# Gate transposes of the scatter moved into the last two steps of the experts stage

### What does this kernel compute?

```python
h = tok(x)                                   # (64, 49, 256)
h = h + attn(layernorm(h))
X = layernorm(h)
logits = sigmoid(einsum('bth,eh->bte', X, Wr))
topk_vals, topk_I = top_k(logits.transpose(0, 2, 1), 6)
...                                          # Q, K, V of each expert, rope, scores, softmax A
AV = einsum('bekm,bemd->bekd', A, V) * topk_vals[..., None]
Xpre = einsum('bekj,eji->beki', AV, Wo)
out = zeros.at[batch, idx_flat].add(Xpre)    # scatter back to the token rows
return h + out
```

### Which lines change?

Routing's `chosen_gate` is turned in steps 8 and 9 of the experts stage: 8 groups (`turn_gates(0)` to `(7)`) of 4 transposes each. They go into the two halves of `p_qk`, which holds the queries and keys until step 7. The 8 fillers of step 8 are taken out. Even groups are copied to SBUF by DVE, odd ones by ACT, all into one tile `gates` of 96 x 3136 that lives on into the scatter. The scatter's own gate transposes, the ACT copies of them and the two waits for them are gone; the 3 fillers at its head stay.

```diff
@@ build_experts, TensorE
+            def turn_gates(q):
+                wait(pe, a_rest, E)
+                wait(pe, d_rope, 2 * E)
+                if q % 2:
+                    wait(pe, a_g, q // 2)
+                else:
+                    wait(pe, d_g, q // 2)
+                for k in range(QUAD):
+                    u = q * QUAD + k
+                    last = nc.tensor.transpose(p_qk[0:ES, q % 2 * 512 + k * TOK:q % 2 * 512 + (k + 1) * TOK],
+                                               chosen_gate[0:TOK, u * ES:(u + 1) * ES], ident[0:TOK, 0:TOK])
+                last.then_inc(m_g, 1)
+
             def step(t, j):
                 if exists(t, E):
                     queries_keys(t, j)
+                if t == E:
+                    turn_gates(0)
+                    turn_gates(1)
                 if exists(t - 2, E):
                     transpose_attention(t - 2)
                 if exists(t - 1, E):
                     scores(t - 1, 1 - j)
+                if t == E + 1:
+                    turn_gates(4)
                 if exists(t - 2, E):
                     attend(t - 2)
                 if exists(t, E):
                     values_turned(t, j)
+                if t == E + 1:
+                    turn_gates(5)
                 if exists(t - 2, E):
                     project(t - 2)
                 if exists(t, E):
                     values(t)
                 if t == E:
-                    keep_clock_up(nc, consts, p_qk, 8)
+                    turn_gates(2)
+                    turn_gates(3)
+                if t == E + 1:
+                    turn_gates(6)
+                    turn_gates(7)
@@ build_experts
+        def turned_gates(copy, q):
+            return copy(gates[:, q * QUAD * TOK:(q + 1) * QUAD * TOK],
+                        p_qk[0:ES, q % 2 * 512:q % 2 * 512 + QUAD * TOK])
@@ build_experts, ScalarE
             def step(t, j):
+                if t == E:
+                    wait(act, m_g, 2)
+                    turned_gates(nc.scalar.copy, 1).then_inc(a_g, 1)
+                if t == E + 1:
+                    wait(act, m_g, 4)
+                    turned_gates(nc.scalar.copy, 3).then_inc(a_g, 1)
...
                     nc.scalar.copy(avT[:], p_av[:, 0:NS]).then_inc(a_av, 1)
+                if t == E + 1:
+                    wait(act, m_g, 6)
+                    turned_gates(nc.scalar.copy, 5).then_inc(a_g, 1)
...
             run(act, step)
+            wait(act, m_g, 8)
+            turned_gates(nc.scalar.copy, 7).then_inc(a_g, 1)
@@ build_experts, VectorE
             def step(t, j):
+                if t == E:
+                    wait(dve, m_g, 1)
+                    turned_gates(nc.vector.tensor_copy, 0).then_inc(d_g, 1)
...
             run(dve, step)
+            for q in (2, 4, 6):
+                wait(dve, m_g, q + 1)
+                turned_gates(nc.vector.tensor_copy, q).then_inc(d_g, 1)
@@ build_scatter, TensorE (turn_gates and its PSUM banks removed)
             def scatter(u):
                 wait(pe, c_back, u + 1)
-                wait(pe, c_gates, u // QUAD + 1)
                 wait(pe, c_fin, u - 2)
-                nc.tensor.matmul(p_f[u % 3][0:TOK, 0:D], gates[u // QUAD % 2][:, u % QUAD * TOK:(u % QUAD + 1) * TOK],
+                nc.tensor.matmul(p_f[u % 3][0:TOK, 0:D], gates[:, u * TOK:(u + 1) * TOK],
                                  back[u % 3][:], start=True, stop=True).then_inc(c_mm, 1)
 
             keep_clock_up(nc, consts, p_f[0], 3)
-            turn_gates(0)
             for u in range(PAIRS + 2):
                 if u < PAIRS:
                     turn_rows(u)
-                    if u % QUAD == 2 and u // QUAD + 1 < NQ:
-                        turn_gates(u // QUAD + 1)
@@ build_scatter, ScalarE
-                if u % QUAD == 0:
-                    q = u // QUAD
-                    wait(act, c_g, q + 1)
-                    wait(act, c_mm, (q - 1) * QUAD)
-                    nc.scalar.copy(gates[q % 2][:], p_g[q % 2][0:ES, 0:QUAD * TOK]).then_inc(c_gates, 1)
```

More of the change, by code:

```diff
@@ L36 @@
 NS = PAIRS * PS
+ES = E * PS
 GROUP = 8
@@ L988, in load_expert_out, with build_experts @@
     sp.dma_start(weights.out[e % 4][:], io["L0_ffn_Wo"][e]).then_inc(weights.out_in[e % 4], 16)
-def build_experts(nc, io, consts, weights, slot_parts, slot_angles, slot_out):
+def build_experts(nc, io, consts, weights, slot_parts, slot_angles, slot_out, chosen_gate, gates):
     with ExitStack() as ctx:
@@ L1024, in build_experts @@
         g_s = sem("g_s")
+        m_g, a_g, d_g = sem("m_g"), sem("a_g"), sem("d_g")
         block = ctx.enter_context(nc.Block())
@@ L1227, in _, with build_scatter @@
                                         ALU.add).then_inc(g_s, 1)
-def build_scatter(nc, io, consts, h_all, slot_out, chosen_gate):
+def build_scatter(nc, io, consts, h_all, slot_out, gates):
     with ExitStack() as ctx:
@@ L1237, in bank @@
             return ctx.enter_context(nc.psum_tensor(name, [P, 512], F32))
-        ES = E * PS
         back = [ctx.enter_context(nc.sbuf_tensor(f"back{j}", [ES, D], F32)) for j in range(3)]
-        gates = [ctx.enter_context(nc.sbuf_tensor(f"gates{j}", [ES, QUAD * TOK], F32)) for j in range(2)]
         final = [ctx.enter_context(nc.sbuf_tensor(f"final{j}", [TOK, QUAD * D], F32)) for j in range(3)]
         p_t = [bank(f"p_t{j}") for j in range(3)]
-        p_g = [bank(f"p_gt{j}") for j in range(2)]
         p_f = [bank(f"p_f{j}") for j in range(3)]
         c_out = [sem(f"c_out{j}") for j in range(3)]
-        c_T, c_back, c_mm, c_fin, c_g, c_gates = (
-            sem(n) for n in ("c_T", "c_back", "c_mm", "c_fin", "c_g", "c_gates"))
+        c_T, c_back, c_mm, c_fin = (sem(n) for n in ("c_T", "c_back", "c_mm", "c_fin"))
         block = ctx.enter_context(nc.Block())
@@ L1261, in _ @@
             ident = consts[:, C_ID:C_ID + P]
[L1263 to L1269, removed]
             def turn_rows(u):
@@ L1333, in build @@
         slot_out = xn2_all
-        build_experts(nc, io, consts, weights, slot_parts, slot_angles, slot_out)
-        build_scatter(nc, io, consts, h_all, slot_out, chosen_gate)
+        gates = ctx.enter_context(nc.sbuf_tensor("gates_turned", [ES, PAIRS * TOK], F32))
+        build_experts(nc, io, consts, weights, slot_parts, slot_angles, slot_out, chosen_gate, gates)
+        build_scatter(nc, io, consts, h_all, slot_out, gates)
 def constants():
```

### Where does the old version spend its time?

The page is one execution under the profiler, slowest core; times in us unless marked ns, Lnnn a source line. Parts: engine busy times, 40 slices in busy tenths (PEclk is TensorE's granted clock), DMA queues, the critical chain, the costliest instruction groups (busy, mean ns, idle before and its releaser), DMA issues. The chain is left out here.

```text
span 450.0 us, 12242 instructions
## 1 busy us (share of the span) xinstructions
PE 400.3 (89%) x4646; PEld 350.6 (78%) x4646; DVE 300.8 (67%) x676; ACT 217.9 (48%) x567; POOL 266.5 (59%) x247
## 2 busy tenths in 40 slices
PE   3896689999999999999999978887499889998796
PEld 3896678898889889888888867666398778997684
DVE  2775467686687688578677768586386576765154
ACT  3433444545546536626735635644103347664463
POOL 8675348869879888978978855534214264541000
PEclk9998699999999999999999999999799999999999
DMA  8431011111211211111110000000200212200044
GB/s 237 181 87 49 2 28 45 39 30 28 56 30 28 56 28 31 33 51 28 30 28 1 4 1 2 4 1 2 76 20 0 77 53 68 76 12 1 0 144 143
DMA packets 10951, 20.41 MB, mean 45 GB/s; under 512 B 1152, under 2 KB 5632, under 8 KB 10896
## 3 DMA queue, kind: packets, MB, share of 16 engines
q1 hardware_dynamic: 10896, 19.64, 14.7%
HBM read 16.43 MB, written 3.21 MB: 44 GB/s over the span
## 5 line engine op out<-in xcount | busy, mean ns | idle before, releaser
L523 ACT COPY probsT<-p_pT 128x392 f32<-128x392 f32 x64 | 28.0, 489 | 70.3 <-PE p_pT L279 70.3
L701 POOL TENSOR_TENSOR patch_lo<-patches,patch_hi 128x588 fp32r<-128x588 f32 x22 | 32.3, 1467 | 27.2 <-ACT patch_hi L459 27.2
L646 DVE TENSOR_REDUCE row_max<-p_s 128x16 f32<-128x784 f32 x32 | 31.2, 974 | 25.2 <-PE p_s L261 25.2
L738 POOL TENSOR_SCALAR xn<-h_all,moments,rstd 98x256 f32<-98x256 f32 x32 | 39.8, 1243 | 3.3
L771 POOL TENSOR_SCALAR xn_all<-h_all,moments,rstd 98x256 f32<-98x256 f32 x32 | 39.4, 1231 | 3.3
L338 PE MATMUL p_s<-w_tok_hi,patch_hi 128*98 128x256 f32 x192 | 31.4, 301 | 7.1 <-ACT w_tok_hi L489 7.1
L475 ACT COPY v_blocks<-p_s 49x128 f32<-49x128 f32 x128 | 33.4, 261 | 8.4 <-PE p_s L316 5.6
L530 ACT ACTIVATE probs<-scores 128x392 f32<-128x392 f32 x64 | 30.9, 532 | 10.6 <-DVE scores L651 10.6
L768 POOL TENSOR_TENSOR rstd<-var_eps,minus_half 98x1 f32<-98x1 f32 x32 | 18.2, 570 | 28.4 <-DVE var_eps L677 28.4
L279 PE MATMUL p_pT<-consts,probs 128*128 128x128 f32 x256 | 35.0, 280 | 0.0
L279 PEld LDWEIGHTS p_pT<-consts,probs 128*128 128x128 f32 x256 | 27.4, 141 | 9.3 <-issue 9.2
(11 more groups left out here) (164 smaller groups left out, 1091.8 us busy)
## 6 DMA issues: line engine op xcount, KB each, us to landing
patches<-in_patchesT SPq DMA_DIRECT2D x27, 294.0 KB, 2.7
out_rows<-final SPq DMA_DIRECT2D x8, 392.0 KB
w_e<-in_L_ffn_Wqkv SPq DMA_DIRECT2D x8, 384.0 KB, 3.2
k_blocks<-in_patchesT SPq DMA_DIRECT2D x5, 294.0 KB, 7.7
wo_e<-in_L_ffn_Wo SPq DMA_DIRECT2D x8, 128.0 KB, 2.5
k_blocks<-in_L_tok_W SPq DMA_DIRECT2D x2, 384.0 KB, 4.8
k_blocks<-in_L_attn_w_qkv SPq DMA_DIRECT2D x1, 768.0 KB, 9.2
consts<-in_consts SPq DMA_DIRECT2D x1, 344.0 KB, 8.8
```

The lines of the kernel that those rows point to most:

```text
L646: nc.vector.tensor_reduce(row_max[:], view(p_s, 0, P, 0, [[512, STRIPS], [T, SH], [1, T]]), AX, ALU.max).then_inc(dve_max, 1)
L701: nc.gpsimd.tensor_tensor(patch_parts[u % 2][1][:], raw_patches(u), patch_parts[u % 2][0][:].bitcast(F32), ALU.subtract).then_inc(pool_plo, 1)
L738: nc.gpsimd.tensor_scalar(xn[u % 2][0:TOK, :], h_all[0:TOK, u * D:(u + 1) * D], moments[0:TOK, 0:1], rstd[0:TOK, 0:1], ALU.subtract, ALU.m ...
```

### What were the times without the change?

| | us |
|---|---|
| median of 3 runs (lowest, highest) | 452.83 (451.35, 452.91) |
| the profiled execution's own time | 451.82 |
| its span in the profile | 450.0 |
| PE busy, share of the span | 400.3, 89% |
| ACT busy | 217.9, 48% |
| DVE busy | 300.8, 67% |
| mean granted TensorE clock, share of full | 0.977 |

### What happened to the run time?

Faster: a run takes 0.79% less time than it did.

| | before | changed |
|---|---|---|
| median of the first comparison (6 runs each) | 452.08 us | 448.08 us |
| lowest to highest | 450.58 to 452.91 | 447.19 to 449.64 |
| profiled execution: its time, its span | 451.82, 450.0 | 447.19, 445.3 |

The ratio is 0.9921, 95% interval 0.9896 to 0.9946. The changed kernel is faster, by 0.5 to 1.0%.

The account below looks back on a forecast made before the run. The prediction took PE alone to bound the scatter, with ACT and DVE following. It summed 2.7 us there and 0.25 us net in the drain to about 3.0 us: 452.83 - 3.0 = 449.8 us, range 448.7 to 450.9.

Parts of the forecast that it names:

- Forecast for the scatter: Scatter stage: waits run over PE alone; removing eight gate transpose groups of 0.34 us from the path gives 2.7 us.
- The output DMAs: Scatter: output DMAs use about two fifths of their engines and should follow the quicker pace.
- groups 0 and 1: Experts' drain: about 0.7 us of PE fits into its 1.10 us wait for normalised attention before 409.90.
- The copy of the last attention: End of step 8: ACT's attention copy, behind group 3's, starts near 415.7 instead of 416.45, giving 0.75 us.
- The last group's copy: Block's end: ACT copies group 7 after the last output copies, 0.48 us that everything waits for.
- the drain's net: Experts' drain: 0.75 us from the earlier attention copy less 0.5 us for group 7's copy, 0.25 us gained.
- The way to the other side: Clock falls in the drain without fillers, returns within the scatter: 5 us more, end near 455; unlikely, slower 0.03.
- The sum of the terms: Whole kernel: 2.7 us from the scatter plus 0.25 us net from the drain, about 3.0 us gained.
- the last step of the sum: Whole kernel: 452.83 us before less 3.0 us gives 449.8 us, 0.7% faster.

### Why the time fell, and where the forecast of it failed

The cause of the gain: in the scatter PE sets the pace, one pair each 0.65 us, and the gate transposes stood in its stream, 0.34 us for every four pairs. The stretch from the scatter's first filler to its last additions fell from 23.82 to 21.27 us, 2.55 us of the 3.13 us that the stretches touched by the change (the drain and the scatter) gained. With only these transposes put back on PE, uncopied and unread, it took 23.73 us. With the ACT copies and waits put back as well it took 23.82 us. The copies and waits were worth 0.09 us: they lay off the path.

The second part is the drain of the experts stage, 0.58 us. It is the net of three terms, which can be told apart by the changed kernel's trace and that of the old kernel with the fillers alone taken out:

- The 8 fillers held PE until 1.4 us after the last normalised attention was ready (414.48 to 415.92 us). With the fillers alone taken out of the old kernel, the drain fell from 13.24 to 11.92 us, by 1.32 us.
- Gate work stands ahead of the last copy of the turned attention, on PE (transposes of groups 2 and 3) and on ACT (the copy of group 3). Counted from the last value transposes of step 7, that attention copy starts at 6.93 us with the fillers merely gone (417.26 - 410.33) and at 7.27 us in the changed kernel (413.91 - 406.64). Cost 0.34 us. No run splits it between the engines. By the same marks 0.27 us of it are there already when PE begins the attention's transposes (6.35 and 6.62 us), and 0.07 us come between that and ACT's copy (0.58 and 0.65 us).
- ACT's copy of the last group stands between its last output copies and the end of the stage. From the start of the attention copy to the scatter's first filler it is 4.99 us without it (422.25 - 417.26) and 5.39 us with it (419.30 - 413.91). Cost 0.40 us.

1.32 - 0.34 - 0.40 = 0.58 us. Of the rest of the new work nothing shows: the copy of the attention in step 8 starts 2.28 us after the last value transposes of step 7 in the changed kernel and 2.27 us before.

Point by point:

- Forecast for the scatter, 8 x 0.34 = 2.7 us, all on PE's path: right in mechanism, 0.15 us too large. Without the first group of transposes the first matmul meets the copy of its rows (a 0.02 us wait, and 0.67 us in the chain instead of 0.52 us), which those transposes had covered.
- The output DMAs would follow the quicker pace: right, the end came 4.7 us after the last additions began, in both kernels.
- In the drain, groups 0 and 1 would fit into PE's wait before the attention of step 8: right, the wait fell from 1.10 to 0.43 us and the attention's copy did not move.
- The copy of the last attention would start 0.75 us earlier: measured 0.98 us (8.25 us after the mark before, 7.27 us now). The copies were taken as coming end to end at their recorded lengths, but they overlap in the trace: ACT's copy of group 3 starts 0.75 us after its two output copies, recorded with 0.86 us, and the attention's copy 0.38 us after that one, recorded with 0.49 us. The overlaps make up the 0.2 us.
- The last group's copy would cost 0.5 us at the end of the stage: 0.40 us, for the same reason. So the drain's net was 0.58 and not 0.25 us.
- The way to the other side, a clock that falls without the fillers and costs about 5 us, did not come. The granted clock was 1.00 in the drain and in the scatter of the changed kernel, and also with the fillers out and nothing in their place, PE then being busy in 7.69 of 11.90 us. The durations agree: the last step's eight attention matmuls took 1.13 us and its four output matmuls 1.56 us with the fillers, without them, and in the changed kernel. The Trainium skill, page "TensorE: Matmul & The Clock Gate", section "Part 4: PE-mode transpose", says that transposes do not count as PE activity in the way that matmuls do, by which replacing fillers with transposes would have made a fall likelier. No fall shows here, and the trace does not tell whether the transposes or the matmuls around them kept the clock.

The sum of the terms was 2.95 us and the traces measured 3.13 us. That the sum came so close is in part luck: the scatter's term was 0.15 us too large and the drain's 0.33 us too small.

What failed is the last step of the sum, "452.83 - 3.0 = 449.8 us", and the range of 1.1 us to either side. It ended 1.75 us above the measured 448.08 us (449.83 before rounding), and three things make that up:

- The base, 0.75 us. The 452.83 us were the median of three runs and stood high. With three more runs the median of the same kernel was 452.08 us, and two later comparisons gave 451.09 us (19 runs) and 451.96 us (11 runs). In the last one the changed kernel was run again and took 448.42 us.
- The gain, 0.13 us: 3.13 us in the touched stretches instead of 3.0.
- The spread of the executions, 0.87 us. The medians of the first comparison differ by 4.00 us, the touched stretches by 3.13 us. The last value transposes of step 7 began anywhere between 406.64 and 410.33 us in seven traces with the same instructions ahead of them. Single runs of the kernel before ranged from 448.9 to 453.6 us.

Half a dozen runs place a median no better than some tenths of a per cent. A gain of 0.7% was measured as 0.8% in the first comparison and as 0.7% when the kernel was run again (intervals 0.5 to 1.0% and 0.5 to 0.9%). Take 3.1 us off the 451.96 us of that comparison, and 448.9 us comes out, 0.4 us from the 448.42 us measured there.

Part of the spread is seen at the very start. In the profiled execution of the old kernel six token matmuls at a time took 1.48 us until 13.9 us and 0.87 us from 14.7 us on:

```profile
12.61 1.48 PE L338 MATMUL p_s<-w_tok_lo,patch_hi 128*98 128x256 f32 x6
13.89 0.96 PE L338 MATMUL p_s<-w_tok_hi,patch_lo 128*98 128x256 f32 x6
14.68 0.87 PE L338 MATMUL p_s<-w_tok_hi,patch_hi 128*98 128x256 f32 x6
15.39 0.88 PE L338 MATMUL p_s<-w_tok_lo,patch_hi 128*98 128x256 f32 x6
```

In that of the changed kernel, whose instructions are the same there, the quick pace came four microseconds earlier:

```profile
8.13 1.49 PE L339 MATMUL p_s<-w_tok_lo,patch_hi 128*98 128x256 f32 x6
9.41 1.25 PE L339 MATMUL p_s<-w_tok_hi,patch_lo 128*98 128x256 f32 x6
10.51 0.88 PE L339 MATMUL p_s<-w_tok_hi,patch_hi 128*98 128x256 f32 x6
11.22 0.87 PE L339 MATMUL p_s<-w_tok_lo,patch_hi 128*98 128x256 f32 x6
```

The first transposes of normalised tokens then began at 16.82 and 14.77 us. In both traces the groups start 1.28 us apart at first and 0.71 us apart later. A factor of 1.8 fits the lower of the clock's two levels, 1.2 instead of 2.4 GHz, though the profile gives the granted clock as 1.00 there too. The Trainium skill, page "TensorE: Matmul & The Clock Gate", section "What's actually happening", says that the number of slow matmuls at the start of one and the same kernel differs from run to run; these two traces agree.

The other part goes with the clock further on. Between the start and step 7 the profile shows the granted clock at the lower level, 0.5 of full, between 40 and 60 and between 317 and 332 us, in four of seven traces near 20 us as well. The total differs from trace to trace (all in us):

| trace | first transposes of tokens | at the lower clock | last value transposes of step 7 |
|---|---|---|---|
| kernel before | 16.82 | 20.5 | 408.20 |
| before, fillers out | 17.14 | 23.9 | 410.33 |
| changed | 14.77 | 20.5 | 406.64 |
| changed, run again | 15.63 | 23.9 | 408.82 |
| changed, transposes back | 15.11 | 23.9 | 408.20 |
| changed drain, old scatter | 14.37 | 27.3 | 408.74 |
| changed, fillers back | 14.97 | 23.9 | 407.87 |

An estimate by least squares over these seven traces gives 1.0 us for each us of the first mark and 0.4 us for each us at the lower clock, and comes within 0.3 us of all of them. Three fitted numbers to seven traces are a correlation and not a proof. The single runs point the same way: of the 30 runs of the kernel before in the two later comparisons the eight with a mean granted clock of 0.981 or more took 448.9 to 450.4 us, the other 22 took 450.7 to 453.6 us. Why the clock falls for longer in one execution than in another stays open. So does one rival: the first mark was late in both traces with the old experts stage and earlier in all five with the changed one. Seven traces do not tell whether that is chance. When the changed kernel was run again, its ratio was 0.9931, which the 3.13 us give by themselves; the interval of 0.9909 to 0.9953 leaves room for about 1 us of such an effect.

### What carries over to other kernels?

Where one engine sets the pace, work moved from it into another stage's waits is worth the time that it took in the chain, and the copies that go with it are worth next to nothing if their engine had slack (0.09 us here). Before fillers or new work go behind the last step of a drain, ask what becomes ready there: fillers that ran past it cost 1.32 us, gate work ahead of the last hand-over of the attention 0.34 us, and the copy behind the last outputs 0.40 us. For a gain of three microseconds compare stretches between fixed marks, which repeat to 0.01 us, forecast the ratio, and give an absolute time a range that covers the spread of the base.

### What did the runs show of the hardware?

- ACT's copies out of PSUM followed each other faster than their recorded durations: a copy of 96 x 392 f32 with 0.49 us recorded started 0.38 us ahead of the next.
- Four transposes of 98 x 98 f32 take 0.34 us of PE's stream (0.085 us each) where 0.247 us is recorded for one; the sum of the recorded durations, 32 x 0.247 = 7.9 us, is three times the measured gain of the scatter, 2.55 us.
- The granted clock held at 1.00 through a drain in which PE was busy for 65% of the time and had waits of up to 1.2 us, without any filler, and its matmuls took as long as with them.
- At the start of the program token matmuls ran at about half their later pace (groups 1.28 us apart, then 0.71 us) while the profile gave the granted clock as 1.00. A clock of 1.00 is worth checking against the durations.
